# Four rope buffers, spread loads, and 64-row score matmuls of alternating heads in a decoder layer

## The edit

Loads: after the maxima of group 0 only x2 is stored, after group 1 xh and xt, after group 2 the residual is loaded, after group 3 the context (1 MB twice). x and its transpose for batch b + 2 are loaded at the end of batch b, once the qkv of batch b + 1 has been read, and no longer in group 1. Rope: each of the four tiles of 128 tokens has its own buffers, and the waits for buffers to come free are gone; they share their memory with `shared_in`. Augmented tiles: ACT makes both copies of a kind in one instruction, and the key tile's columns move by one. Transposed queries: DVE copies both halves, ACT only the keys. Scores: every matmul of the two kinds contracts over the 64 rows of its own head in place of 128, and in `transposed` the pieces of `scoresT` of head h and of `scores` of head h + 7, which lie in different halves, alternate. PE, DVE and ACT have their orders in the context step changed. The column of minus ones that meets the maxima moves from 32 to 48.

```diff
...
         xT = carve_k([P, KC, T], F32)
-        qk_sb = carve_w([P, 2, 2 * C], F32)
-        qk_sq = carve_w([P, 2, 2 * C], F32)
-        qk_cos = carve_w([P, 2, 2 * C], F32)
-        qk_sin = carve_w([P, 2, 2 * C], F32)
-        qk_ss = sb("qk_ss", [P, 2, 2 * H], F32)
+        rope = carve_w([P, 4, NT, 2 * C], F32)
+        qk_sb, qk_sin, qk_cos, qk_sq = (rope[:, z] for z in range(4))
+        shared_in = rope[:, 0:2].rearrange("p z i c -> p z (i c)")
+        qk_ss = carve_x([P, NT, 2 * H], F32)
         aug = carve_k([P, 2, 2, H, 64], F16)
...
-            def batch(b, first, last):
+            def load_next(b):
+
+                sp.wait_ge(rstd1_ready, at(b, 2, 2))
+                sp.sem_inc(passed, 1)
+                sp.wait_ge(qkv_done, at(b, NT, NT))
+                sp.sem_inc(passed, 1)
+                load_x(b + 1)
+
+            def batch(b, first, last, more):
                 for g in range(NG):
...
                     for par in range(2):
-                        sp.dma_start(QT[32 + 64 * par:33 + 64 * par, HG * g + par:HG * g + HG:2, :],
+                        sp.dma_start(QT[48 + 64 * par:49 + 64 * par, HG * g + par:HG * g + HG:2, :],
                                      mT[2 * par:2 * par + 2, g % 2, :]).then_inc(max_rows, 16)
...
                         store_x2(b - 1)
+                    if g == 1 and not first:
                         store_xh(b - 1)
-                    if g == 1 and not first:
                         store_xt(b - 1)
+                    if g == 0 and first:
+                        load_next(0)
+                    if g == 2 and not first:
+
                         load_res(b)
-                        load_ctx(b)
-                    if g == 1 and not last:
-                        sp.wait_ge(rstd1_ready, at(b, 2, 2))
-                        sp.sem_inc(passed, 1)
-                        sp.wait_ge(qkv_done, at(b, NT, NT))
-                        sp.sem_inc(passed, 1)
-                        load_x(b + 1)
-                    if g == 2 and not first:
-
                         sp.wait_ge(xh_stored, at(b, 32, 0))
...
                             sp.dma_start(shared_in[:, w, :], A[name]).then_inc(stage_in[w], 16)
+                    if g == 3 and not first:
+                        load_ctx(b)
+                if more:
+                    load_next(b + 1)
                 if last:
...
             sp.dma_start(res_dram[N:N + MB, :], A["x"][0, 0:MB, :]).then_inc(consts_in, 16)
-            batch(0, True, False)
-            with sp.Fori(1, B - 1) as b:
-                batch(b, False, False)
-            batch(B - 1, False, True)
+            batch(0, True, False, True)
+            with sp.Fori(1, B - 2) as b:
+                batch(b, False, False, True)
+            batch(B - 2, False, False, False)
+            batch(B - 1, False, True, False)
             store_x2(B - 1)
...
-                u = i % 2
-                if i >= 2:
-                    dve.wait_ge(normed, at(b, NT, i - 1))
                 dve.wait_ge(qkv_done, at(b, NT, i + 1))
...
                 nc.vector.tensor_tensor(
-                    qk_cos[:, u, :].rearrange("p (w h d) -> p w h d", w=2, d=D),
-                    ps[:, 3 + u, :].rearrange("p (w h d) -> p w h d", w=2, d=D),
+                    qk_cos[:, i, :].rearrange("p (w h d) -> p w h d", w=2, d=D),
+                    ps[:, 3 + i % 2, :].rearrange("p (w h d) -> p w h d", w=2, d=D),
                     cos[:, i].unsqueeze(2).to_broadcast([P, 2, H, D]), ALU.mult).then_inc(cos_ready, 1)
                 dve.wait_ge(sq_ready, at(b, NT, i + 1))
-                nc.vector.tensor_reduce(qk_ss[:, u, :], qk_sq[:, u, :].rearrange("p (g d) -> p g d", d=D),
+                nc.vector.tensor_reduce(qk_ss[:, i, :], qk_sq[:, i, :].rearrange("p (g d) -> p g d", d=D),
                                         AX_X, ALU.add).then_inc(ss_ready, 1)
...
-                u = i % 2
                 dve.wait_ge(root_ready, at(b, NT, i + 1))
...
                     dve.wait_ge(rstd1_ready, at(b, 2, 2))
-                link(nc.vector.tensor_scalar(qk_ss[:, u, :], qk_ss[:, u, :], eps1[:, i:i + 1], None, ALU.add),
+                link(nc.vector.tensor_scalar(qk_ss[:, i, :], qk_ss[:, i, :], eps1[:, i:i + 1], None, ALU.add),
                      "front", front_step, b, FRONT)
-                link(nc.vector.reciprocal(qk_ss[:, u, :], qk_ss[:, u, :]), "front", front_step, b, FRONT)
+                link(nc.vector.reciprocal(qk_ss[:, i, :], qk_ss[:, i, :]), "front", front_step, b, FRONT)
             def rope_norm(b, i):
-                u = i % 2
                 dve.wait_ge(rope_ready, at(b, NT, i + 1))
-                nc.vector.tensor_tensor(qk_sin[:, u, :].rearrange("p (g d) -> p g d", d=D),
-                                        qk_cos[:, u, :].rearrange("p (g d) -> p g d", d=D),
-                                        qk_ss[:, u, :].unsqueeze(2).to_broadcast([P, 2 * H, D]),
+                nc.vector.tensor_tensor(qk_sin[:, i, :].rearrange("p (g d) -> p g d", d=D),
+                                        qk_cos[:, i, :].rearrange("p (g d) -> p g d", d=D),
+                                        qk_ss[:, i, :].unsqueeze(2).to_broadcast([P, 2 * H, D]),
                                         ALU.mult).then_inc(normed, 1)
...
                 dve.wait_ge(aug_hi, at(b, NT, i + 1))
-                for w, c in ((0, 16), (1, 33)):
+                for w, c in ((0, 16), (1, 32)):
                     ins = nc.vector.tensor_tensor(
                         aug[:, u, w, :, c:c + D],
-                        qk_sin[:, u, w * C:(w + 1) * C].rearrange("p (h d) -> p h d", d=D),
+                        qk_sin[:, i, w * C:(w + 1) * C].rearrange("p (h d) -> p h d", d=D),
                         aug[:, u, w, :, 0:D], ALU.subtract)
...
                 t = half(6).rearrange("p (h t) -> p h t", t=P)
-                nc.vector.tensor_copy(QT[0:64, 0::2, i * P:(i + 1) * P], t[0:64]).then_inc(qt_ready, 1)
+                for par in range(2):
+                    r = slice(64 * par, 64 * par + 64)
+                    ins = nc.vector.tensor_copy(QT[r, par::2, i * P:(i + 1) * P], t[r])
+                ins.then_inc(qt_ready, 1)
...
                     rope_inverse(n, 2)
+                    aug_low(n, 1)
+                    rope_norm(n, 2)
                 for f in range(NF):
...
                         if f == 0:
-                            aug_low(n, 1)
                             rope_inverse(n, 3)
+                            rope_norm(n, 3)
                         if f == 1:
-                            rope_norm(n, 2)
                             query_T(n, 0)
-                        if f == 2:
-                            rope_norm(n, 3)
                             aug_low(n, 2)
...
                             query_T(n, 1)
-                        if f == 4:
                             aug_low(n, 3)
...
                             query_T(n, 2)
-                        if f == 6:
+                        if f == 7:
                             query_T(n, 3)
-                if more:
-                    maxima(n, 0)
+                            maxima(n, 0)
+                residual2(b, 0)
+                if more:
                     maxima(n, 1)
-                residual2(b, 0)
-                if more:
-                    maxima(n, 2)
                 norm3(b, 0)
...
                 if more:
+                    maxima(n, 2)
+                norm3(b, 1)
+                if more:
                     maxima(n, 3)
-                norm3(b, 1)
                 residual2(b, 2)
...
                     sc.wait_ge(augT_done, at(b, NT, i - 1))
-                for w, step in ((0, 33), (1, 16)):
-                    src = qk_sin[:, u, w * C:(w + 1) * C].rearrange("p (h d) -> p h d", d=D)
-                    for c in range(2):
-                        ins = nc.scalar.copy(aug[:, u, w, :, step * c:step * c + D], src)
+                for w, step in ((0, 32), (1, 16)):
+                    src = qk_sin[:, i, w * C:(w + 1) * C].rearrange("p (h d) -> p h d", d=D)
+                    ins = nc.scalar.copy(aug[:, u, w, :, 0:2 * step].rearrange("p h (z c) -> p h z c", z=2)[:, :, :, 0:D],
+                                         src.unsqueeze(2).to_broadcast([P, H, 2, D]))
                 ins.then_inc(aug_hi, 1)
...
                 sc.wait_ge(augT_done, at(b, NT, i + 1))
-                nc.scalar.copy(QT[64:128, 1::2, i * P:(i + 1) * P],
-                               half(6).rearrange("p (h t) -> p h t", t=P)[64:128])
                 nc.scalar.copy(KT[:, :, i * P:(i + 1) * P],
...
                     rope_root(n, 2)
+                    rope_root(n, 3)
                     aug_high(n, 1)
-                    rope_root(n, 3)
                 for f in range(NF):
...
                         if f == 3:
+                            key_T(n, 1)
                             aug_high(n, 3)
-                            key_T(n, 1)
```

(104 more changed lines are left out.)

## What the kernel has to compute

```python
x = x + attn(layernorm(x), W_kqv, W_proj, q_norm_w, k_norm_w)
x = x + xattn(layernorm(x), ctx, ctx, ctx)
x = x + ffn(layernorm(x), gate_w, ..., sbd)

# attn
q = q * cos + rotate_half(q) * sin; k = k * cos + rotate_half(k) * sin
q = rms_norm(q, q_norm_w); k = rms_norm(k, k_norm_w)
scores = where(causal, -inf, einsum("bhtd,bhsd->bhts", q, k) / sqrt(D))
y = einsum("bhts,bhsd->bhtd", softmax(scores), v)
# xattn
h1 = einsum("eth,efh->etf", x, w1); h2 = einsum("eth,efh->etf", x, v1)
return einsum("etf,efh->eth", gelu(h1) * h2, w2)
```

## Baseline

| what | value |
|---|---|
| median of three runs | 1538.83 us (1538.31 to 1540.86) |
| profiled execution, its own time | 1534.56 us |
| span of the profiled execution | 1532.7 us |
| PE busy | 1323.8 us (86%) |
| DVE busy | 951.5 us (62%) |
| ACT busy | 697.3 us (45%) |
| POOL busy | 668.3 us (44%) |
| mean granted clock of TensorE | 0.949 of full |

### Profiler output for the unedited kernel

How to read it: one execution, slowest core, us unless ns; L and a number is a source line. 1 busy time by engine, 2 the same in 40 slices (tenths; PEclk the granted TensorE clock), 3 DMA queues, 4 the chain that set the end, 5 groups by cost and what they waited for, 6 DMA issues and landing times.

```text
span 1532.7 us, 32772 instructions
## 1 busy us (share of the span) xinstructions
PE 1323.8 (86%) x9538; PEld 889.5 (58%) x9539; DVE 951.5 (62%) x2594; ACT 697.3 (45%) x1309; POOL 668.3 (44%) x1136
## 2 busy tenths in 40 slices
PE   5689798887988898879878799886999999999993
PEld 2245345444453454444535466554888888888883
DVE  4867777678677686787764464433555556555562
ACT  3555564654545645556472565643323223232230
POOL 4252351623524525235151246774355455554551
PEclk9699999999998999999999899998999999999997
DMA  4000400304003012040040436563222323333234
GB/s 147 29 1 1 139 0 24 114 0 138 1 0 138 0 40 98 0 138 1 14 151 14 173 135 149 141 129 128 33 45 48 47 48 46 45 47 47 48 46 125
DMA packets 61773, 102.19 MB, mean 67 GB/s; under 512 B 7711, under 2 KB 51181, under 8 KB 59197
## 3 DMA queue, kind: packets, MB, share of 16 engines
q1 hardware_dynamic: 44685, 80.99, 16.6%
q0 software_dynamic: 17024, 20.53, 8.8%
HBM read 74.30 MB, written 31.60 MB: 69 GB/s over the span
## 4 chain that ended last, share of the span: by engine, by line
PE 58%; ACT 9%; DVE 9%; issue 8%; POOL 7%; DMA 7%; SPq 0%; DVEq 0%; ACTq 0%; POOLq 0%
PE ps L1743 14%; PE ps L1729 14%; PE ps L1509 7%; PE ps L1463 4%; POOL slot_dram L1312 3%; PE ps L1499 3%; PE ps L1429 3%; DMA work_region<-in_wu 3%; PE ps L1451 3%; DMA weights_region<-work_region 3%; ACT work_region L1033 2%; PE ps L1662 2%; PE ps L1393 2%; DVE ps L624 2%; POOL weights_region L1319 2%
## 5 line engine op out<-in xcount | busy, mean ns | idle before, releaser
L1192 ACT ACTIVATE work_region<-ps,bup 128x256 f32<-128x256 f32 x312 | 130.7, 470 | 320.8 <-PE ps L1729 317.0
L624 DVE CUSTOM_DVE_ANT_0 ps<-ps,work_region 128x512 f32<-128x512 f32 (+3 forms) x512 | 234.5, 523 | 28.6 <-PE ps L1429 25.5
L1743 PE MATMUL ps<-weights_region,work_region 128*128 x1872 | 219.4, 273 | 4.9 <-DVE work_region L960 0.5
L1729 PE MATMUL ps<-work_region,weights_region 128*128 128x256 f16 x1872 | 213.6, 275 | 1.1 <-DVE work_region L952 1.1
L1053 ACT ACTIVATE weights_region<-ps 128x512 f32<-128x512 f32 (+1 forms) x256 | 167.1, 700 | 85.7 <-PE ps L1451 82.5
L1258 POOL TENSOR_SCALAR_AFFINE_SELECT weights_region<-weights_region 128x128 f32<-128x128 f32 x512 | 138.4, 298 | 142.2 <-ACT weights_region L1053 140.5
L1743 PEld LDWEIGHTS ps<-weights_region,work_region 128*128 128x128 f16 x1872 | 176.5, 98 | 39.0 <-issue 17.5
L1729 PEld LDWEIGHTS ps<-work_region,weights_region 128*128 x1872 | 184.5, 99 | 23.9 <-issue 1.3
L1358 POOL DMA_INDIRECT res_dram<-work_region,g_dest x78 | 134.8, 1728 | 80.9 <-DVE work_region L974 63.2
L1214 POOL TENSOR_TENSOR rstd<-mv,minus_half 128x1 f32<-128x1 f32 x64 | 37.7, 589 | 266.8 <-DVE mv L528 266.8
L1429 PE MATMUL ps<-weights_region 128*128 128x512 f16 (+3 forms) x512 | 115.2, 317 | 33.5 <-DVE work_region L624 28.6
(11 more groups left out here) (158 smaller groups left out, 2070.0 us busy)
## 6 DMA issues: line engine op xcount, KB each, us to landing
work_region<-in_x SPq DMA_DIRECT2D x16, 512.0 KB, 4.8
weights_region<-in_ctx SPq DMA_DIRECT2D x8, 1024.0 KB, 7.5
weights_region<-in_ctxT SPq DMA_DIRECT2D x8, 1024.0 KB, 9.6
work_region<-in_wu SPq DMA_DIRECT2D x8, 1024.0 KB, 7.3
work_region<-in_wd SPq DMA_DIRECT2D x8, 1024.0 KB
work_region<-in_xT SPq DMA_DIRECT2D x8, 512.0 KB, 10.3
x_dram<-work_region SPq DMA_DIRECT2D x8, 512.0 KB, 3.0
xh_dram<-work_region SPq DMA_DIRECT2D x8, 512.0 KB, 2.8
```

Source lines behind the costliest of these rows:

```text
L624: ins = nc.vector.tensor_tensor_reduce(ps[:, 3 + r, c:c + w], ps[:, 3 + r, c:c + w], mask[:, T - w:T], 1.0, -BIG, ALU.add, ALU.max, mx[:, ...
L1192: nc.scalar.activation(m_gelu[:, q % 2, f % 2, :], ps[:, q, (f % 2) * MB:(f % 2 + 1) * MB], ACT.Gelu, bias=bup[:, bass.ds(e, 1), f:f + 1]. ...
L1729: ins = nc.tensor.matmul(ps[:, f // 2, (f % 2) * MB:(f % 2 + 1) * MB], weights[:, 0, w, bass.ds(e, 1), c:c + P].rearrange("p o n -> p (o n)"),
L1743: ins = nc.tensor.matmul(ps[:, 4 + u, i * C:(i + 1) * C], a[:, f, i * P:(i + 1) * P], weights[:, 1, w, bass.ds(e, 1), f * C:(f + 1) * C].r ...
```

## On the chip

The edit saved 0.77% of the run time.

The changed kernel takes 1523.59 us (median of 9 runs, 1521.39 to 1524.75) against 1535.64 us before (9 runs, 1526.11 to 1540.86): ratio 0.9923, 95% interval 0.9898 to 0.9949. That is 12 us, where 41 were forecast.

What follows compares the result with a forecast made beforehand. The prediction held that no engine binds throughout phase one. It took 31 us from the loads and 10 us from the context step, none from the 64-row matmuls: 41 us less, 1498 us, between 1470 and 1520.

Steps and rivals of the forecast that it cites:

- The step that failed: Score matmuls: contracting over 64 rows gains nothing; PE passes as many columns, and DVE's maxima and ACT's exponentials set the pace.
- The rival: Head loop: clock drops, four value groups pay 1.5 us each over eight batches, 48 us, 1546 us; slower had chance 0.06.
- The loads: Head loop: spreading loads over the groups saves 5.1 us in each of six batches, 31 us.
- The mechanism of the wait: Head loop: maxima of four heads, issued behind 3 MB of loads, reach PE after 3.1 us of waiting, which goes.
- the low clock behind the hole: Head loop, behind PE's wait: 1.5 us on the value matmuls and about 0.5 us on those beside them, saved.
- The context step: Moved copy, four rope buffers and an output matmul filling a wait save 1.5 us net a batch, seven times: 10 us.
- the one copy of 1.01 us: Context step: ACT's copy of query rows goes to DVE, out of PE's 2.9 us wait for ACT's copies.

## Looking back

### Why the prediction was wrong

The head loop is the stretch of a batch in which the transposed scores of its 16 heads pass.

**The step that failed** is that the 64-row matmuls "move nothing that ends last", since PE passes as many columns and DVE's maxima and ACT's exponentials set the pace of a head. The columns are as many, but not at the same clock. Contracting the scores over 64 rows in place of 128 took the granted clock of the changed kernel's third head loop from 1.00 to 0.72 (0.79 in every other batch), and that is the main cause of the small gain: with 128 rows put back in the changed kernel, and nothing else, it took 0.968 of the time before (1477.9 us) in place of 0.992 (1523.6 us), and the head loop 32.6 us in place of 36.1. The ratios make it 2.5% (0.9923 / 0.968 = 1.025), some 37 us of 1536; the traces lie 42 us apart, the two medians, from different rounds, 45.7. From the other side, the 64 rows alone in the kernel before, with their alternation, made it 1.7% slower (1553.6 against 1524.8 us), with the clock of the head loop at 0.73.

**How the clock costs time.** With the low clock PE becomes the engine that ends the head loop: busy 34.9 of 36.7 us, where with 128 rows it is busy 30.0 of 32.6. Not the score matmuls alone pay. The 32 value matmuls, full in rows and untouched, take 3.9 us at the low level and 2.36 at the full one. The clock fell at the start of the loop, some 2 us behind a wait of PE for DVE's maxima, 1.7 us, and then stayed at the low level for 17 us in which PE was busy 16.8. The wait alone doesn't do that. With 128 rows put back it stands in the same place, 1.8 us, and the clock held behind it in five batches of seven and was low for 3.4 us in the other two. With 128 rows and the old loads it fell behind that wait in five of seven, each time for 3.4 us. With the 64 rows of the change it fell in all seven, and stayed low for 10.2 or 17.1 us. So what the 64 rows take away, above all, is the clock's return. It stayed low as well with the two kinds of scores no longer alternating (0.73 in the loop), so the running side by side is not the cause. The Trainium skill, in "TensorE: Matmul & The Clock Gate", section "Part 1: The HAM clock gate", says that the default state is throttled and activity releases the throttle; these runs agree if a 64-row matmul counts as less activity than a 128-row one, which the page doesn't say. How the chip counts rows, and whether the changes between 64-row and 128-row matmuls within the loop have a part in it, no run here shows.

**The rival had the mechanism, and its price was near by luck.** The prediction named a clock that drops through the head loop as the strongest way to the other side and priced it at 48 us, from a value group's 1.5 us, four groups a batch, eight batches. It took place, at some 37 us, but it was given a chance of 0.06. The price left the score matmuls out and slowed all four value groups. In the traces of the changed kernel with 64 and with 128 rows PE is busy 24 us longer with the values (99.6 against 75.5) and 31.5 us longer with the two kinds of scores (262.9 against 231.4), part of it in time in which it waited otherwise. Nothing in the profile before could tell whether matmuls of 64 rows hold the clock, since that kernel had none; a step that no row bears on deserved a larger chance and a wider range.

**A smaller cost of the same rows** comes where 64-row and 128-row matmuls take turns. At full clock a group of four scores and eight output matmuls took 2.57 us with 64 rows and 2.28 with 128; the stretch of context outputs, which holds three such groups and more, took 19.6 against 18.7 us. With the 64 rows alone in the kernel before it grew likewise, from 17.3 to 18.2. In "TensorEngine Tiling (Array Packing)", section "Tiling Modes", the Trainium skill says that changing the tiling mode drains TensorE. The 0.3 us would fit; no run here separates a drain from another cost of the 64-row matmuls. The same section has different tiles work in parallel; the trace agrees, with matmuls of the two halves starting at the same 272.38 us. The alternation is worth 1.9 us a head loop (36.1 against 38.0 without it).

**The loads**: 31 us were forecast, 5.1 us in each of six batches, 3.1 of them the wait. The mechanism of the wait was right. PE's 18.8 us of waiting for row maxima vanished, and with the spread loads alone in the kernel before the mean head loop of these batches fell from 37.0 to 33.5 us, 21 us in six. The rest was mis-sized: 2 us for the low clock behind the hole had been read from one batch, whose head loop took 38.3 us, and given to all six; three of them took 35.6 to 35.8 at clocks of 0.97 to 1.00. In timed runs the loads alone brought 0.86% (interval 0.56 to 1.17), 13 us. The Trainium skill's "DMA: Bandwidth & Descriptors", section "Queues, rings and completion order", states that on each DMA engine the descriptors of a ring are consumed in order. The traces agree with a small transfer that lands late behind large ones of its queue: 2.6 to 4.3 us of waiting behind 3.5 MB of loads (the prediction counted 3 MB; the residual's 0.5 MB was issued there too), none behind the 1 MB of stores that the change leaves ahead of the same rows.

**The context step**: 1.5 us a batch were forecast, 10 us in all. The stretch from the first hidden to the first output matmul fell from 25.2 to 20.2 us, and the outputs behind it grew from 17.3 to 18.7 with 128 rows, since a group of scores moved into them: 3.5 us net, about 25 us in seven batches. With the old loads and 128 rows the period is 3.8 us shorter than before. The forecast took the one copy of 1.01 us out of PE's wait and no more, though ACT was busy 20.5 of 25.2 us in that stretch; in each of four tiles it lost that copy, and it became free for the next step of the chain. Which part, the copies, the four buffers or the order, brings how much was not run.

**The sum.** Without the 64 rows the change takes 0.968 of the time, 49 us less of 1536, and the 64 rows give 37 back: 12. The spread loads alone in the kernel before (0.9914) and the rest of the change with 128 rows and the old loads (0.9899) multiply to 0.981, and both together made 0.968. In the profiled executions the parts do add up: 3.9 and 3.8 us a batch alone, 7.9 together. For the two parts alone those were the fastest of the runs, which spread over 8 and 15 us, while with both parts the spread was 2.5 us; and the trace of the kernel before is of an execution 10 us over its median in the rounds of the loads. What the slower runs lost, beyond a mean clock that was lower by 0.002 to 0.013, stays open, as no trace shows them.

Of the 42 us between the spans of the changed kernel with 64 and with 128 rows, 35 arise by the last context output (826.2 against 791.5 us). In the shared expert behind it PE waited 11.9 us for its input in one and 6.1 in the other; that part of the program is the same in both, and was not followed further.

### What to carry to other kernels

Before a contraction is cut to fewer rows, ask what sets the pace if PE's clock halves: the matmul itself costs the same columns, and the whole stretch around it, full matmuls included, can pay. Zero rows that are contracted over for nothing were worth 2.5% here. Try such a packing by itself, apart from changes of loads and order, because a wait elsewhere can hide its cost (with the 64 rows alone the mean of six head loops grew by 0.1 us, the last one, which has no such wait, by 5.4) and a gain elsewhere its sign. And when a wait is priced in a loop, read it in every pass: the cost of one batch was not that of six.

### What the runs showed of the hardware

The granted clock stayed at its low level while PE was busy 99% of a stretch (16.82 of 17 us) mostly with matmuls of 64 rows, paired or not, and held with 128 rows at a lower busy share (29.96 of 32.6 us), half of those rows being zeros. The 99% is in part an effect of the low clock, which lengthens each matmul (the 32 value matmuls took 3.9 us in place of 2.36). So neither PE's busy share nor the useful arithmetic told whether the clock holds; the rows that an instruction spans did. Behind a wait of 1.8 us the clock was low for 3.4 us or not at all with 128 rows, and behind one of 1.7 us for 6.8 to 17.1 us with 64. A group of four score and eight output matmuls took 0.3 us longer when the scores had 64 rows (2.57 against 2.28 us). Times of one kernel varied from run to run along with its mean clock (1506.9 us at 0.955, 1522.2 at 0.942). The spread was 15 us there and 14 us for the kernel before, which both wait for the row maxima in the head loop; without that wait it was 2.5 us with 128 rows, 3.4 with 64, and still 7.8 with the spread loads alone.
